# One-hot rows of one index made by ScalarE instead of VectorE, and four chunks of a step made before the search's comparisons

## Chip, cores and metric

One Trainium2 chip, one of its cores. The metric is the device time of one launch in microseconds (us). Engines are called PE (TensorE), DVE (VectorE), ACT (ScalarE), POOL (GpSimd) and SP (the engine that issues most transfers).

## What is computed

The reference is a small transformer layer: patch tokens and text tokens are joined, a linear attention with a second-order feature map is added, and then a product-key feed-forward layer with 8 heads and 8 experts per head out of 128 x 128 is added. The part that matters here is the last one:

```python
sub_scores = jnp.einsum('nhcf,hcef->nhce', qh, keys)
s, idx = jax.lax.top_k(sub_scores, K)
all_scores = (s[:, :, 0, :, None] + s[:, :, 1, None, :]).reshape(-1, H, K * K)
all_idx = (idx[:, :, 0, :, None] * E + idx[:, :, 1, None, :]).reshape(-1, H, K * K)
best_s, best_pos = jax.lax.top_k(all_scores, K)
indices = jnp.take_along_axis(all_idx, best_pos, axis=-1)
w_down = w_down_embed[indices]
w_up = w_up_embed[indices]
x = jnp.einsum('nd,nhkd->nhk', q_tok, w_down)
x = jax.nn.gelu(x)
vals = x * jax.nn.softmax(best_s, axis=-1)
out = jnp.einsum('nhk,nhkd->nd', vals, w_up)
```

Each token picks 64 rows (8 heads, 8 experts) of two tables of 16,384 rows.

## The kernel before, in words

Tokens are worked in 18 tiles of 128. Two tiles are patches; the sixteen others are the images' texts, in six groups of three (the last group has one). In each group the first tile is **dense** and the other two are **gathered**. A gathered tile fetches its 64 rows per token by 64 indirect transfers of POOL (`gather`); they are used one tile later, in four quarters of 16 rows each: DVE makes dot products (`dots`), ACT the gelu (`gelu`), DVE the factors (`factors`), ACT scales 16 rows (`scale_up`, L446), PE sums them (`sum_up`, L920). A dense tile instead goes over the whole tables: a matrix of weights (token by expert) is built, products of all table rows with the token are made (`products`, L954, and `gelu_dense`, L465), multiplied by the weights (`weigh`, L703), and summed over the other table (`sums`, L965).

The weight matrix of a dense tile comes from one-hot rows. Its 64 token pairs are handled in 16 **chunks** of four. For each of a chunk's four columns, `one_hots` on DVE makes two tiles of 128 x 128: `hot_i` (1 where the row number equals the first index, L691) and `hot_w` (the softmax weight where it equals the second index, L692). PE multiplies them (`weights`, L941, 16 matmul records per chunk) into the PSUM tile `A`, and ACT copies the result out with two copies (`copy_weights`, L455). The one-hot rows have four buffers (`HOTS_BUF`), so chunk s waits for PE to have read chunk s-4 (`s_wgt_p`); PE's chunk s waits for the copies of chunk s-2 (`s_wgt`), since `A` is used in two halves.

The engines run their own programs in the order in which they are written, with semaphores between them. Each tile is one `step`: ACT squares the attention scores (L500, L503, signals `s_sq`), DVE adds and masks (L739, signals `s_p`), PE makes the attention output (L1029), DVE divides (L757 to L759, `s_on`), PE and ACT transpose (L1036, L510), PE projects (L1038), DVE adds the residual (L775) and normalizes, PE makes the search's scores (L1053, L1054), and DVE searches (`search`: L633 and L636 on the scores, L653 and L657 on the candidate sums, then the comparisons L661 to L666), which ends in the indices (L802) and in `dif` (L670), which ACT exponentiates (L531).

The work of another tile is put between these at numbered **places** 0 to 7, by tables of counts written out by hand: `HOTS` for `one_hots`, `WEIGHTS` for `weights` and `copy_weights`, `PRODUCTS`, `WEIGHED` and `SUM` for the others. The first list of `HOTS` and `WEIGHTS` is for the first gathered step of a group (j = 0, chunks 0 to 11), the second for the second (j = 1, chunks 12 to 15). On DVE, place 0 stands before the wait for `s_sq`, 1 after `s_on`, 2 after the token is normalized, 4 after the first part of the search, 5 before the candidates' indices (L657), 6 after the comparisons. The weight chunks of a group use the scalars that ACT copies at the end of the dense step (L540). The last group has no gathered steps: its 16 chunks, products and sums stand between the six last quarters (`LAST`), chunks 0 to 7 with the first and 8 to 15 with the second. PE does not start on the scores of a step (L1006) before the chunks made so far are copied out of `A`, and from place 4 on it waits for the search's first part (`s_topk`).

Of the kernel before, what the change touches and what calls it, by code (L numbers as in the profile page):

```python
# [27 lines left out]
ACT = mybir.ActivationFunctionType  # L28
# [32 lines left out]
CP = 4  # L61
CHUNKS = P // 2 // CP
WBUF = 8
WBUF_FREE = 5
HOTS_BUF = 4
# [3 lines left out]
def program(nc, patches, txt, tok_w, tok_b, w_q, w_kv, w_out, wq_ffn, bq, keys, table,  # L69
            down_t, up_t, out):  # L70
    ctx = ExitStack()
    with ctx:
# [6 lines left out]
        def sem(name):  # L79
            return ctx.enter_context(nc.semaphore(name))  # L80
# [8 lines left out]
        bias = sb("bias", [P, 2 * PH])  # L89
# [8 lines left out]
        number = sb("number", [P, P])  # L98
# [115 lines left out]
        s_lots, s_lots_p, s_scal = sem("s_lots"), sem("s_lots_p"), sem("s_scal")  # L214
        s_skip, s_resd, s_outd = sem("s_skip"), sem("s_resd"), sem("s_outd")
        s_hot, s_wgt_p, s_wgt = sem("s_hot"), sem("s_wgt_p"), sem("s_wgt")
        s_prod_p, s_gelu, s_weighed = sem("s_prod_p"), sem("s_gelu"), sem("s_weighed")
        s_table = [sem(f"s_table{n}") for n in range(WBUF)]
        s_sum_p = sem("s_sum_p")
# [25 lines left out]
        def quarters(i, j):  # L245

            if j == 0:
                return [(tile(i - 1, 0), 0, 2), (tile(i - 1, 0), 0, 3), (tile(i - 1, 1), 1, 0)]
            return [(tile(i - 1, 1), 1, q) for q in (1, 2, 3)]
# [161 lines left out]
                gather(t)  # L411

        WEIGHTS = [[2, 2, 2, 2, 0, 1, 2, 1], [2, 2, 0, 0, 0, 0, 0, 0]]
        HOTS = [[2, 3, 3, 0, 2, 1, 1, 0], [3, 1, 0, 0, 0, 0, 0, 0]]
        PRODUCTS = [0, 3, 6, 2, 9, 4, 3, 5]
        WEIGHED = [0, 2, 7, 0, 6, 6, 5, 6]
        SUM = [5, 4, 5, 0, 7, 0, 2, 9]
# [12 lines left out]
        def _(act):  # L430
# [5 lines left out]
            def gelu(t, q):  # L436
                act.wait_ge(s_x, t * QUARTERS + (q + 1))
                nc.scalar.activation(g[:, q * CH:(q + 1) * CH], x[:, q * CH:(q + 1) * CH],
                                     ACT.Gelu_apprx_tanh).then_inc(s_g, 1)

            def scale_up(t, q, first=0, last=CH):

                act.wait_ge(s_vals, t * QUARTERS + (q + 1))
                for k in range(q * CH + first, q * CH + last):
                    up = rows[:, k, D:2 * D]
                    ins = nc.scalar.activation(up, up, ACT.Copy, scale=vals[:, k:k + 1])  # L446
                    if k % 4 == 3:
                        ins.then_inc(s_scaled, 1)

            def copy_weights(i, chunks):  # L450

# [39 lines left out]
                act.wait_ge(s_v_p, f + 1)  # L491
                nc.scalar.copy(va[:, :, 0:DH], B[:, 0:P].rearrange("p (h j) -> p h j", j=DH)).then_inc(s_v, 1)

            def step(f, three, patch=None, dense=None, work=nothing, ahead=None):

                if three[0]:
                    gelu(three[0][0], three[0][2])

                act.wait_ge(s_s_p, f + 1)
                ins = nc.scalar.activation(pT[:].rearrange("p (l g) n -> p l (g n)", g=HG), A[:, :, 0:HG * P],  # L500
# [46 lines left out]
            def gathered_step(i, j):  # L547
                f = i * GROUP + 3 + j
                front = spread(copy_weights, i, WEIGHTS[j], j * sum(WEIGHTS[0]))
                back = spread(gelu_dense, i, PRODUCTS) if j else nothing  # L550

                def work(place):
                    front(place)
                    back(place)
                step(f, quarters(i, j), work=work, ahead=(f + 1, None, f - 1))

            act.wait_ge(s_fold, 1)
            nc.scalar.copy(mt[:].rearrange("p c n -> p (c n)"), A[:].rearrange("p a n -> p (a n)")).then_inc(s_fold_c, 1)
# [8 lines left out]
            for n, (t, j, q) in enumerate(LAST):  # L567
                gelu(t, q)
                if n < 2:
                    copy_weights(i, range(n * CHUNKS // 2, (n + 1) * CHUNKS // 2))  # L570
                elif n < 4:
                    gelu_dense(i, range((n - 2) * SLICES // 2, (n - 1) * SLICES // 2))
                scale_up(t, q)

        @block.vector
        def _(dve):
# [103 lines left out]
            def one_hots(i, chunks):  # L680

                for s in chunks:
                    if s == 0:
                        dve.wait_ge(s_scal, i + 1)
                    if i * CHUNKS + s >= HOTS_BUF:

                        dve.wait_ge(s_wgt_p, i * CHUNKS + (s - HOTS_BUF + 1))
                    buf = s % HOTS_BUF
                    for n in range(CP):
                        i_of, j_of, w_of = (scal[:, a, CP * s + n:CP * s + n + 1] for a in range(3))  # L690
                        nc.vector.tensor_scalar(hot_i[:, buf, n, :], number[:], i_of, None, ALU.is_equal)  # L691
                        last = nc.vector.tensor_scalar(hot_w[:, buf, n, :], number[:], j_of, w_of, ALU.is_equal,  # L692
                                                       ALU.mult)
                    last.then_inc(s_hot, 1)
# [191 lines left out]
        def _(pe):  # L886
# [44 lines left out]
            def weights(i, chunks):  # L931

                for s in chunks:
                    pe.wait_ge(s_hot, i * CHUNKS + (s + 1))
                    if s >= 2:
                        pe.wait_ge(s_wgt, i * CHUNKS + (s - 1))
                    buf = s % HOTS_BUF
                    for n in range(CP):
                        for h in range(2):
                            r = slice(h * NK, (h + 1) * NK)  # L940
                            last = mm(A[:, 2 * (s % 2) + h, n * P:(n + 1) * P], hot_i[r, buf, n, :],  # L941
                                      hot_w[r, buf, n, :], start=True, stop=True)
                    last.then_inc(s_wgt_p, 1)
# [213 lines left out]
```

## Time and profile before

| | us |
|---|---|
| median of 3 runs | 1185.55 |
| lowest, highest | 1179.95, 1188.3 |
| the profiled execution | 1188.47 |
| its span, first to last instruction | 1186.7 |
| PE busy | 959.8 (81%) |
| DVE busy | 918.9 (77%) |
| ACT busy | 554.0 (47%) |
| POOL busy | 799.8 (67%) |

All rows below come from the profiled execution. Times in a timeline are from the start of the span, so the durations of a stage can be read as differences. A row's busy time can overlap the next row's by a tenth or two of a microsecond, since instructions of an engine are pipelined: how often an engine starts one more of a kind is read from a run of them, not from the duration of one.

### The profile page before, as it was taken

To read this page: it belongs to the slowest core of one execution; us is meant where nothing else is said; L and a number is where in the kernel's file an instruction comes from. 1 tells how busy PE (TensorE), PEld (TensorE's weight loads), DVE (VectorE), ACT (ScalarE), POOL (GpSimd) and SP (SyncE) were. 2 spreads that over 40 slices of the span, in tenths; PEclk is the share of its full clock that TensorE was granted. 3 is DMA by queue.
4 is the path that set the end of the run, shared out by engine and by line. 5 is a ranking of instruction groups with operands and counts; after the bars stand their busy time and mean duration, and the time that the engine had idled before them with its cause. 6 is when DMAs were issued, how large, how long until landed. Compare 5 with 4: busy or idle time off the path is not lost.

```text
span 1186.7 us, 20906 instructions
## 1 busy us (share of the span) xinstructions
PE 959.8 (81%) x6361; PEld 730.6 (62%) x6361; DVE 918.9 (77%) x4795; ACT 554.0 (47%) x1427; POOL 799.8 (67%) x789
## 2 busy tenths in 40 slices
PE   6744676898976798988698977698988688987999
PEld 5423263677763677674567674467784467774777
DVE  1568889797789789679889689969688979599550
ACT  1003255566245657243756344647334565527570
POOL 1057777777777777777778776778775778775700
PEclk9956768898989799988898999789998799999999
DMA  2023343587754478745377754368764367773765
GB/s 85 2 65 98 104 149 104 154 266 247 235 151 122 136 243 262 232 147 153 98 249 250 226 184 132 98 221 270 225 191 121 105 222 257 240 238 98 246 209 154
DMA packets 98690, 207.46 MB, mean 175 GB/s; under 512 B 19473, under 2 KB 24338, under 8 KB 98578
## 3 DMA queue, kind: packets, MB, share of 16 engines
q0 software_dynamic: 36864, 100.71, 28.5%
q1 hardware_dynamic: 61138, 105.15, 26.6%
q8 instruction: 51, 0.84, 0.3%
q14 instruction: 61, 0.50, 0.1%
q10 hardware_dynamic: 576, 0.26, 0.1%
HBM read 204.87 MB, written 1.18 MB: 174 GB/s over the span
## 4 chain that ended last, share of the span: by engine, by line
PE 59%; DVE 25%; ACT 6%; issue 6%; POOL 3%; DMA 1%; ACTq 0%; DVEq 0%
PE X L954 16%; PE X L965 14%; PE ACC L920 10%; DVE stage L692 6%; PE A L941 5%; DVE stage L691 5%; PE A L1053 5%; DVE rows L607 3%; POOL rows L406 3%; DVE top_i L636 3%; ACT rows L446 2%; PE B L1029 2%; DVE top L633 1%; PE A L1054 1%; ACT gd L455 1%
## 5 line engine op out<-in xcount | busy, mean ns | idle before, releaser
L406 POOL DMA_INDIRECT rows<-in_table,idx x768 | 796.0, 1036 | 324.5 <-issue 233.3
L446 ACT ACTIVATE rows<-rows,vals 128x128 f32<-128x128 f32 x768 | 229.6, 393 | 10.5 <-DVE vals L615 10.5
L941 PE MATMUL A<-stage 64*128 64x128 f32 x1536 | 137.4, 336 | 108.7 <-issue 66.4
L954 PE MATMUL X<-q2Td,stage 128*128 128x128 f32 x1536 | 203.6, 294 | 19.6 <-ACT stage L465 19.3
L954 PEld LDWEIGHTS X<-q2Td,stage 128*128 128x128 f32 x1536 | 197.4, 207 | 30.3 <-issue 28.1
L920 PE MATMUL ACC<-rows,ident 128*128 128x512 f32 x384 | 198.6, 658 | 10.4 <-ACT rows L446 10.4
L941 PEld LDWEIGHTS A<-stage 64*128 64x128 f32 x1536 | 120.4, 235 | 127.8 <-issue 80.4
L965 PEld LDWEIGHTS X<-stage,gd 128*128 128x128 f32 x1536 | 174.8, 192 | 5.3 <-issue 5.3
L965 PE MATMUL X<-stage,gd 128*128 128x128 f32 x1536 | 176.8, 275 | 0.0
L465 ACT ACTIVATE stage<-X 128x512 f32<-128x512 f32 x192 | 114.0, 596 | 124.9 <-PE X L954 117.1
L703 DVE TENSOR_TENSOR gd<-gd,stage 128x512 f32<-128x512 f32 x192 | 125.6, 690 | 58.3 <-ACT stage L465 57.8
L607 DVE CUSTOM_DVE_ANT_0 rows<-rows,qin 128x128 f32<-128x128 f32 x768 | 167.0, 284 | 1.1 <-DMA rows<-in_table,idx 1.1
L455 ACT COPY gd<-A 128x512 f32<-128x512 f32 x192 | 101.8, 591 | 137.6 <-PE A L941 131.9
L692 DVE TENSOR_SCALAR stage<-number,scal 128x128 f32<-128x128 f32 x384 | 137.6, 359 | 0.0
L920 PEld LDWEIGHTS ACC<-rows,ident 128*128 128x128 f32 x384 | 75.9, 213 | 89.0 <-issue 75.0
L691 DVE TENSOR_SCALAR stage<-number,scal 128x128 f32<-128x128 f32 x384 | 113.4, 296 | 10.3 <-ACT scal L540 9.9
L633 DVE MAX8 top<-A 128x8 f32<-128x128 f32 x288 | 61.2, 283 | 43.6 <-PE A L1054 43.6
L636 DVE FIND_INDEX8 top_i<-top,A 128x8 uint32<-128x128 f32 x288 | 76.9, 290 | 0.0
L1053 PE MATMUL A<-mt,q2T 128*128 128x512 f32 x96 | 59.4, 704 | 7.0 <-ACT gd L455 6.3
L607 DVE DVE_READ_ACCUMULATOR2_ANT x<- 128x1 f32 x768 | 60.8, 79 | 0.0
L1029 PE MATMUL B<-va,pT 128*128 128x17 f32 x288 | 39.1, 280 | 10.3 <-DVE pT L739 10.3
L471 ACT COPY xnT<-B 128x128 f32<-128x128 f32 x18 | 4.8, 264 | 91.0 <-PE B L978 91.0
(151 smaller groups left out, 868.7 us busy)
## 6 DMA issues: line engine op xcount, KB each, us to landing
stage<-in_down_t SPq DMA_DIRECT2D x192, 256.0 KB, 4.2
stage<-in_up_t SPq DMA_DIRECT2D x192, 256.0 KB, 3.7
rows<-in_table,idx POOLq DMA_INDIRECT x768
h<-in_txt SPq DMA_DIRECT2D x16, 64.0 KB
gd<-in_patches SPq DMA_DIRECT2D x1, 768.0 KB
out<-res SPq DMA_DIRECT2D x10, 64.0 KB
gd<-in_wq_ffn SPq DMA_DIRECT2D x1, 512.0 KB, 6.0
gd<-in_keys SPq DMA_DIRECT2D x1, 512.0 KB, 6.5
```

Source lines behind the costliest of these rows:

```text
L406: nc.gpsimd.indirect_dma_start(rows[:, k, :], None, table, bass.IndirectOffsetOnAxis(ap=idx[:, j, k:k + 1], axis=0)).then_inc(s_rows[c], 16)
L446: ins = nc.scalar.activation(up, up, ACT.Copy, scale=vals[:, k:k + 1])
L465: nc.scalar.activation(act_x[:, s % GELU_BUF, :], X[:, s % 2, :], ACT.Gelu_apprx_tanh).then_inc(s_gelu, 1)
L607: last = nc.vector.tensor_tensor_reduce(rows[:, k, 0:D], rows[:, k, 0:D], qin[:, t % QIN_BUF, :], 1.0, 0.0, ALU.mult, ALU.add, x[:, k:k + 1])
L691: nc.vector.tensor_scalar(hot_i[:, buf, n, :], number[:], i_of, None, ALU.is_equal)
L692: last = nc.vector.tensor_scalar(hot_w[:, buf, n, :], number[:], j_of, w_of, ALU.is_equal, ALU.mult)
L703: nc.vector.tensor_tensor(part, part, act_x[:, s % GELU_BUF, :], ALU.mult).then_inc(s_weighed, 1)
L920: last = mm(ACC[:], ident[:], rows[:, 4 * n:4 * n + 4, D:2 * D], start=n == 0, stop=n == NK // 4 - 1)
L941: last = mm(A[:, 2 * (s % 2) + h, n * P:(n + 1) * P], hot_i[r, buf, n, :], hot_w[r, buf, n, :], start=True, stop=True)
L954: last = mm(X[:, s % 2, n * P:(n + 1) * P], w[:, n, :], q2Td[:], start=True, stop=True)
L965: last = mm(X[:, 0, 0:D], gd_j[:, s * SL + n, :], w[:, n, :], start=False, stop=s * SL + n == E - 1)
L1053: mm(A[:, a, :], inputs[:], mt[:, a // 2, (a % 2) * 512:(a % 2 + 1) * 512], start=True, stop=False)
```

## The change

`hot_i` is no longer made by DVE. ACT makes it in two stages: the square of (index minus row number), four times per chunk, and then one instruction over the chunk's 512 columns, 1 minus that square, clipped below at 0. DVE keeps `hot_w`. PE waits for both. On ACT the new function `hot_rows` is called at the places of `HOTS`; at place 0 it stands before the squaring of the attention scores, at the others ahead of `copy_weights`. It makes the squares of one chunk ahead of the clipping of the one before. In the table `HOTS`, the first gathered step's counts at the places 4, 5, 6 go from 2, 1, 1 to 2, 2, 0: chunk 11 moves from behind the comparisons to before them. In the last group ACT makes the rows two chunks ahead of its copies.

```diff
-        HOTS = [[2, 3, 3, 0, 2, 1, 1, 0], [3, 1, 0, 0, 0, 0, 0, 0]]
+        HOTS = [[2, 3, 3, 0, 2, 2, 0, 0], [3, 1, 0, 0, 0, 0, 0, 0]]
...
+            def hot_rows(i, chunks):
+
+                def squares(s):
+                    if i * CHUNKS + s >= HOTS_BUF:
+                        act.wait_ge(s_wgt_p, i * CHUNKS + (s - HOTS_BUF + 1))
+                    for n in range(CP):
+                        ins = nc.scalar.activation(hot_i[:, s % HOTS_BUF, n, :], number[:], ACT.Square, scale=-1.0,
+                                                   bias=scal[:, 0, CP * s + n:CP * s + n + 1])
+                    ins.then_inc(s_off, 1)
+
+                if len(chunks) and chunks[0] == 0:
+                    act.wait_ge(s_scal, i + 1)
+                for s in chunks:
+                    if s == chunks[0]:
+                        squares(s)
+                    if s + 1 in chunks:
+                        squares(s + 1)
+                    act.wait_ge(s_off, i * CHUNKS + (s + 1))
+                    nc.scalar.activation(hot_i[:, s % HOTS_BUF, :, :], hot_i[:, s % HOTS_BUF, :, :], ACT.Relu, scale=-1.0,
+                                         bias=1.0).then_inc(s_hot_i, 1)
...
                 if three[0]:
                     gelu(three[0][0], three[0][2])
+                hots(0)
 
                 act.wait_ge(s_s_p, f + 1)
...
                 def work(place):
+                    if place:
+                        hots(place)
                     front(place)
                     back(place)
...
                 if n < 2:
-                    copy_weights(i, range(n * CHUNKS // 2, (n + 1) * CHUNKS // 2))
+                    for s in range(n * CHUNKS // 2, (n + 1) * CHUNKS // 2, 2):
+                        hot_rows(i, range(s, s + 2))
+                        copy_weights(i, range(max(s - 2, 0), s))
+                    if n == 1:
+                        copy_weights(i, range(CHUNKS - 2, CHUNKS))
...
                     for n in range(CP):
-                        i_of, j_of, w_of = (scal[:, a, CP * s + n:CP * s + n + 1] for a in range(3))
-                        nc.vector.tensor_scalar(hot_i[:, buf, n, :], number[:], i_of, None, ALU.is_equal)
+                        j_of, w_of = (scal[:, a, CP * s + n:CP * s + n + 1] for a in range(1, 3))
...
                     pe.wait_ge(s_hot, i * CHUNKS + (s + 1))
+                    pe.wait_ge(s_hot_i, i * CHUNKS + (s + 1))
```

ACT at the start of a first gathered step, from the first quarter's gelu to the copy of the attention output (`q2T`), before:

```order
L438 ACTIVATE g<-x 128x16
L500 ACTIVATE pT<-A 128x1024
L503 ACTIVATE hit<-A 128x128
L455 COPY gd<-A 128x128x4 x4
L446 ACTIVATE rows<-rows,vals 128x128 x16
L455 COPY gd<-A 128x128x4 x4
L510 COPY q2T<-B 128x128
```

The same stretch of the changed kernel (L457 are the squares, L469 the clipping, both in the tile `stage`; the rest have moved by some lines):

```order
L439 ACTIVATE g<-x 128x16
L457 ACTIVATE stage<-number,scal 128x128 x8
L469 ACTIVATE stage<-stage 128x512 x2
L523 ACTIVATE pT<-A 128x1024
L526 ACTIVATE hit<-A 128x128
L477 COPY gd<-A 128x128x4 x4
L447 ACTIVATE rows<-rows,vals 128x128 x16
L457 ACTIVATE stage<-number,scal 128x128 x8
L469 ACTIVATE stage<-stage 128x512
L457 ACTIVATE stage<-number,scal 128x128 x4
L469 ACTIVATE stage<-stage 128x512 x2
L477 COPY gd<-A 128x128x4 x4
L533 COPY q2T<-B 128x128
```

Two chunks' rows now stand ahead of the squaring, and three chunks' rows between the 16 scaled rows and the copies of the weights.

ACT in the last group, from the scalars to the first scaled rows, before:

```order
L540 COPY scal<-B 64x192 x2
L438 ACT_TABLE_LOAD
L438 ACTIVATE g<-x 128x16
L455 COPY gd<-A 128x128x4 x16
L446 ACTIVATE rows<-rows,vals 128x128 x16
```

And in the changed kernel, the first part of the same stretch:

```order
L563 COPY scal<-B 64x192 x2
L439 ACT_TABLE_LOAD
L439 ACTIVATE g<-x 128x16
L457 ACTIVATE stage<-number,scal 128x128 x8
L469 ACTIVATE stage<-stage 128x512 x2
L457 ACTIVATE stage<-number,scal 128x128 x8
L469 ACTIVATE stage<-stage 128x512 x2
L477 COPY gd<-A 128x128x4 x4
```

The copies of eight chunks stood in one run; now each pair of chunks has eight squares and two clippings in front of an earlier pair's copies.

## Rows read from the trace of the kernel before

**Rows 1.** The page: busy time (share of the span) xinstructions of each engine.

```profile
PE 959.8 (81%) x6361; PEld 730.6 (62%) x6361; DVE 918.9 (77%) x4795; ACT 554.0 (47%) x1427; POOL 799.8 (67%) x789
```

**Rows 2.** The page's chain that ended last: shares of the span by line.

```profile
PE X L954 16%; PE X L965 14%; PE ACC L920 10%; DVE stage L692 6%; PE A L941 5%; DVE stage L691 5%; PE A L1053 5%; DVE rows L607 3%; POOL rows L406 3%; DVE top_i L636 3%; ACT rows L446 2%; PE B L1029 2%; DVE top L633 1%; PE A L1054 1%; ACT gd L455 1%
```

**Rows 3.** Busy time in stretches: a first and a second gathered step.

```profile
core 0: us, PE busy (x) PEld busy (x) DVE busy (x) ACT busy (x) POOL busy (x), PEclk, DMA share, GB/s
515.05:579.19 64.14, 46.25 (x271) 30.66 (x271) 59.07 (x328) 34.42 (x89) 48.56 (x49) 0.79 0.42 124
579.19:648.41 69.22, 60.59 (x415) 48.58 (x414) 58.29 (x266) 42.75 (x102) 54.30 (x49) 0.93 0.70 226
```

**Rows 4.** Timeline of ACT, first gathered step and next start: start, us, what, idle.

```profile
516.35 0.21 ACT L438 ACTIVATE g<-x 128x16 f32<-128x16 f32 x1
516.59 1.02 ACT L500 ACTIVATE pT<-A 128x1024 f32<-128x1024 f32 x1
...
522.14 4.79 ACT L446 ACTIVATE rows<-rows,vals 128x128 f32<-128x128 f32 x16
...
531.85 0.28 ACT L510 COPY q2T<-B 128x128 f32<-128x128 f32 x1
...
566.07 4.79 ACT L446 ACTIVATE rows<-rows,vals 128x128 f32<-128x128 f32 x16
...
577.79 0.22 ACT L438 ACTIVATE g<-x 128x16 f32<-128x16 f32 x1
580.60 1.02 ACT L500 ACTIVATE pT<-A 128x1024 f32<-128x1024 f32 x1 [2.59 <-PE A L1011]
```

**Rows 5.** Timeline of DVE, the same step.

```profile
515.07 0.29 DVE L691 TENSOR_SCALAR stage<-number,scal 128x128 f32<-128x128 f32 x1 [2.33 <-ACT scal L540]
515.27 0.34 DVE L692 TENSOR_SCALAR stage<-number,scal 128x128 f32<-128x128 f32 x1
...
518.74 0.28 DVE L827 COPY resd<-X 128x128 f32<-128x128 f32 x1
518.94 1.21 DVE L739 SCALAR_TENSOR_TENSOR pT<-pT,tri 128x1024 f32<-128x1024 f32 x1
...
533.02 0.29 DVE L775 TENSOR_TENSOR h<-h,B 128x128 f32<-128x128 f32 x1 [0.56 <-PE B L1038]
```

**Rows 6.** Timeline of PE, the same step and the next step's start.

```profile
517.83 3.30 PE L941 MATMUL A<-stage 64*128 64x128 f32 x32 [2.17 <-ACT hit L503]
...
526.82 4.02 PE L941 MATMUL A<-stage 64*128 64x128 f32 x32 [2.70 <-issue]
...
571.72 2.08 PE L941 MATMUL A<-stage 64*128 64x128 f32 x16 [6.18 <-issue]
...
579.19 0.73 PE L1006 MATMUL A<-qkT 16*128 16x128 f32 x16
...
581.84 2.06 PE L941 MATMUL A<-stage 64*128 64x128 f32 x32 [1.28 <-ACT hit L503]
...
590.07 1.57 PE L941 MATMUL A<-stage 64*128 64x128 f32 x16 [2.47 <-DVE stage L692]
```

**Rows 7.** Busy time of line L941 alone in one stretch; 0.50 is the granted clock.

```profile
526.82:530.84 4.02, 4.02 (x32) 3.57 (x32) 0.50 0.43 114
```

**Rows 8.** Timeline of ACT in the last group.

```profile
1060.87 0.22 ACT L438 ACTIVATE g<-x 128x16 f32<-128x16 f32 x1
...
1094.44 4.78 ACT L446 ACTIVATE rows<-rows,vals 128x128 f32<-128x128 f32 x16
```

**Rows 9.** Timeline of PE in the last group.

```profile
1095.77 5.40 PE L920 MATMUL ACC<-rows,ident 128*128 128x512 f32 x8 [2.34 <-ACT rows L446]
```

**Rows 10.** Timeline of ACT: copies in a run, no operand per partition.

```profile
553.63 0.27 ACT L471 COPY xnT<-B 128x128 f32<-128x128 f32 x1 [4.68 <-PE B L978]
553.79 0.22 ACT L474 COPY cur<-keep 128x32 f32<-128x32 f32 x1
...
583.05 2.05 ACT L455 COPY gd<-A 128x512 f32<-128x512 f32 x4 [1.26 <-PE A L941]
```

More of the change, by code:

```diff
@@ L216, in program @@
         s_hot, s_wgt_p, s_wgt = sem("s_hot"), sem("s_wgt_p"), sem("s_wgt")
+        s_off, s_hot_i = sem("s_off"), sem("s_hot_i")
         s_prod_p, s_gelu, s_weighed = sem("s_prod_p"), sem("s_gelu"), sem("s_weighed")
@@ L492, in project, with step @@
                 nc.scalar.copy(va[:, :, 0:DH], B[:, 0:P].rearrange("p (h j) -> p h j", j=DH)).then_inc(s_v, 1)
-            def step(f, three, patch=None, dense=None, work=nothing, ahead=None):
+            def step(f, three, patch=None, dense=None, work=nothing, ahead=None, hots=nothing):
                 if three[0]:
                     gelu(three[0][0], three[0][2])
+                hots(0)
                 act.wait_ge(s_s_p, f + 1)
@@ L550, in gathered_step @@
                 back = spread(gelu_dense, i, PRODUCTS) if j else nothing
+                hots = spread(hot_rows, i, HOTS[j], j * sum(HOTS[0]))
                 def work(place):
+                    if place:
+                        hots(place)
                     front(place)
                     back(place)
-                step(f, quarters(i, j), work=work, ahead=(f + 1, None, f - 1))
+                step(f, quarters(i, j), work=work, ahead=(f + 1, None, f - 1), hots=hots)
             act.wait_ge(s_fold, 1)
```

## The prediction

> **What bounds the kernel now.** The page's busy times come first [rows 1]: PE, DVE and POOL all stand at two thirds to four fifths of the span and ACT at less than half, so by its sum ACT looks like the engine with room. The chain that ended last says where DVE counts [rows 2]: the line that makes `hot_i` (L691) holds 5% of the span, some 59 us, and `hot_w` (L692) 6%. The busy times by stage [rows 3] say in which stage: in a group's first gathered step DVE works 59.07 of 64.14 us and PE 46.25, at a mean granted clock of 0.79; in the second one PE has 60.59 of 69.22. So the first gathered step, the start of the second, and the last group's chunks are paced by the making of one-hot rows. The question is what paces them when half of the rows come from ACT's queue, which is in order too. For that I read the timelines of ACT, DVE and PE at one group's start [rows 4 to 6] and replay them with the new instructions in their places. All five groups with gathered steps run the same program.
>
> **What the change costs and saves, per chunk.** DVE: 8 pairs of L691 and L692 run from 515.07 to 518.74 [rows 5], 0.46 us a pair, of which L691 takes 0.20 (515.07 to 515.27). A chunk's four pairs take 1.83 us; without L691, 1.04. DVE saves 0.8 us per chunk, 77 us over the 96 chunks.
>
> ACT: a square of 128 x 128 with an operand per partition has no row. The nearest is `scale_up`, the same size and also with one operand per partition: 16 in 4.79 us [rows 4], 0.29 us each. The other end is a copy of that size without such an operand, 0.16 us from start to start [rows 10]. I take 0.29. The clipping over 512 columns is priced by the copies of 512 columns: four in 2.05 us, 0.49 us each in a run and 0.6 alone [rows 10]. A chunk is 4 x 0.29 + 0.49 = 1.66 us, two are 3.33, three 4.99; 96 chunks add 159 us to ACT's 554. With the copies out of `A`, 0.98 us per chunk, ACT needs 2.64 us per chunk where DVE needed 1.83. At the low end it needs 0.16 x 4 + 0.49 + 0.98 = 2.11, still more.
>
> The Trainium skill (ScalarE: Activation LUTs, section What ACT_TABLE_LOAD costs) says that an ACTIVATE costs a fixed part plus 0.833 ns per element, that each pointer operand adds about 93 ns, and that successive ones overlap by 93. Estimated from that page a square of 128 columns comes every 294 ns with the pointer bias and every 200 ns without; the `scale_up` rows agree with the first [rows 4], and by it the sum stays as it is.
>
> **First gathered step, front.** ACT's gelu is out at 516.56 and its Square of the scores starts at 516.59 [rows 4]. Two chunks now stand between: it starts 3.3 us later, and so do `s_sq` and PE's first chunk, which had waited for exactly that (517.83, after ACT) [rows 6]. DVE makes its two chunks in 2.1 us instead of 3.7 and then waits: the masking goes from 518.94 [rows 5] to 521.15, +2.2. Here the freed DVE gains nothing.
>
> **Place 1.** ACT next copies chunks 0 and 1, scales 16 rows (4.7 us), and only then makes the three chunks 2, 3, 4 (4.99), copies 2 and 3, and turns the attention output (L510, 531.85 before [rows 4]). With PE at full clock: chunks 0 and 1 are copied at 524.4, rows scaled at 529.1, one-hots made at 534.1, copies at 536.1, so L510 is 4.2 us late. PE at half clock takes 2 us per chunk instead of 1: 32 matmuls took 4.02 us after a wait of 2.70 us [rows 6], at a granted clock of 0.50, which is 1.2 GHz [rows 7], against 2.06 us at 581.84 [rows 6]. Now PE waits over 5 us before chunks 0 and 2. Then scaling ends at 531.1, the one-hots at 536.1, chunk 3 on PE at 538.2, copied at 539.3: 7.4 us late. DVE's residual had followed the projection at 533.02 [rows 5], so it, the second normalization, chunks 4 to 7 and the search's scores are all 4.2 to 7.4 us late; DVE meanwhile stands idle. Places 2 and 4 hold three and two chunks' rows on ACT as well, but PE is then behind with the scaled rows, so I add nothing for them.
>
> **After the search's scores** DVE is the pacer again and gets 0.8 us per chunk back: 1.6 for chunks 8 and 9, of which 0.8 before PE's chunk 8. The move of chunk 11 takes away PE's wait of 6.18 us at 571.72 [rows 6]. What comes next there is ACT: it scales the last quarter's rows (566.07, 4.79 us [rows 4]), then copies chunk 11, and PE may start the next step's scores only then. With the 16 rows starting 3.3 to 6.2 us later, that is at 566.07 + 3.3 + 4.7 + 1.0 = 575.1 to 578.0, against 579.19 [rows 6]: 4.1 to 1.2 us early. The move repays part of the delay.
>
> **Second gathered step.** Before its Square ACT waits for the search's `dif`, loads two tables and makes a gelu, which ended at 578.01; then it sat idle 2.59 us until 580.60 [rows 4]. It is on time at best, and up to 2.8 us late when copy 11 is (577.7 plus the 3.1 us of exponential and table loads); three chunks (4.99) now fill and overrun that idle: Square 2.4 to 5.2 us late. PE's chunk 12 follows (581.84 before [rows 6]), at either clock: 2.4 late, or 5.2 and 2 more. Then chunk 15: its rows stand on ACT behind the copies of 12 and 13 and 16 scaled rows. Low: copies done 587.2, rows scaled 591.9, four squares and a clipping 1.8, so 593.8. High: 592.1, 596.8, 598.7. PE had started it at 590.07 [rows 6]: +3.7 to +8.6 us. From there PE runs its products nearly without gaps, so this is what a group loses. The longer waits make the half clock likely; I take **6.5 us per group, 32 us for five**.
>
> **Last group.** ACT is free at 1061.1 after the gelu and reached the second 16 scaled rows at 1094.44 [rows 8]. Its new queue up to there: 16 x 1.66 = 26.6 for the rows, 16 x 0.98 = 15.7 for copies, 4.7 for the first scaled rows, in all 47.0, plus some 0.6 of waits for the last chunks: 1108.7, so 14.3 us late. PE's sum ended at 1101.2 [rows 9] after those scaled rows, and the table's products follow it; nothing there overtakes. DVE, which saves 12.8 us, waits. I take **+14**; with the cheap square a chunk of rows costs 1.13 and it is +6.
>
> **Sum.** 1188.47 (profiled, span 1186.7) + 32 + 14 = 1234.5. The profiled execution is 2.9 us above the median of the three runs, 1185.55, so I predict 1232.
>
> **Rivals.**
> *Cheap squares.* If a square goes every 0.16 us, three chunks take 3.4 us and not 5: the front is 2.3 late instead of 3.3, place 1 about 1.5 to 4.5, and the repaid waits cover it; a group loses 0 to 2 us, the last one 6. About 1185.55 + 5 + 6 = 1197. Against it stand the 0.29 us of `scale_up` [rows 4]. Chance 0.08.
> *DVE's relief decides (faster).* In the first gathered step ACT is idle 64.14 - 34.42 = 29.7 us and needs 12 x 1.66 = 19.9 [rows 3]: by sum it fits. If the rows were ready whenever PE asks, DVE's 12 x 0.8 = 9.6 us would be gained in each of five steps; with the last group's +14 that gives 1185.55 - 48 + 14 = 1151. It decides at place 1: L510 would have to start before 531.85. Against it stands the order: rows 2 to 4 come after 16 scaled rows. Chance 0.08.
> *The move of chunk 11 balances.* The repaid wait is up to 6.18 us per group [rows 6]; were it repaid in full and the second step's front 2.4 late only, groups would lose about nothing and only the last group's 14 would stay: near 1197 again. Chance 0.08.
> *ACT late in the second step too.* Chunks 14 and 15 are copied late, and the gelus of the products wait behind; 3 us more per group at the high end of 8.6: 1185.55 + 5 x 11.6 + 14 = 1258. Chance 0.10.
> My own case gets the remaining 0.66.
>
> **How the numbers follow.** Its own range is 5 x 3.7 + 12 = 30 to 5 x 8.6 + 16 = 59: 1216 to 1245. The range wanted reaches down towards the two cases near 1197 and up into the last: 1200 to 1252. Within 1% of 1185.55, about what a measurement can tell from no change, ends at 1197.4: the two cases near there are split, half within and half above, 0.08 and 0.08, and with a margin for sizes I give 0.10 for within. Slower by over 1%: 0.81; faster 0.09.
>
> **What the profile of the changed kernel would show.** ACT's Square of the scores in a first gathered step some 3.3 us after the gelu; DVE idle before the masking; PE's third and fourth chunk waiting for the clipping on ACT, with a granted clock near 0.5; no wait for chunk 11 at the end of the search; a first gathered step with more PE and less DVE share; the last group's chunks at about 2.6 us each, ACT nearly without idle. Squares near 0.2 us, or ACT waiting for PE in front of its copies at place 1, would make the prediction wrong.

## The result, and the profile after

The changed kernel takes 1228.7 us (median of 4 runs, 1227.48 to 1232.09) beside 1183.17 us for the kernel before, measured with it: a ratio of 1.0395, 95% interval 1.0368 to 1.0421. It is 45.5 us slower; 46.5 were forecast, and the time lies inside the range.

The page of the profiled execution (span 1228.2 us, 41.5 above the one of before), its busy times, its chain by line, and the groups of the new lines (L457 the squares, L469 the clipping, L722 `hot_w`):

```profile
span 1228.2 us, 21048 instructions
...
PE 973.4 (79%) x6361; PEld 751.9 (61%) x6361; DVE 844.9 (69%) x4411; ACT 713.6 (58%) x1907; POOL 796.3 (65%) x789
...
PE X L985 15%; PE X L996 14%; PE ACC L950 10%; PE A L972 6%; PE A L1084 5%; ACT stage L457 5%; ACT rows L447 4%; DVE stage L722 3%; DVE top_i L667 3%; DVE rows L638 3%; PE B L1060 3%; ACT gd L477 2%; ACT stage L469 2%; DVE top L664 1%; PE A L1085 1%
...
L972 PE MATMUL A<-stage 64*128 64x128 f32 x1536 | 146.6, 359 | 134.8 <-ACT hit L526 66.9
...
L722 DVE TENSOR_SCALAR stage<-number,scal 128x128 f32<-128x128 f32 x384 | 104.5, 362 | 29.7 <-PE A L972 19.5
...
L457 ACT ACTIVATE stage<-number,scal 128x128 f32<-128x128 f32 x384 | 118.2, 397 | 0.0
```

Against [rows 1], DVE is 74 us less busy and ACT 160 us more: 159 were forecast. Against [rows 2], L691's 5% of the chain has gone to ACT's L457 (5%) and L469 (2%), and `hot_w` from 6% to 3%: the chain has changed engine, not got shorter. PE's matmuls of the chunks (L972) now wait 66.9 us behind ACT's second Square (L526), the instruction that signals `s_sq`. PE's idle time just before these matmuls is 134.8 us in all; in the kernel before it was 108.7:

```profile
L941 PE MATMUL A<-stage 64*128 64x128 f32 x1536 | 137.4, 336 | 108.7 <-issue 66.4
```

The copies of the scalars divide the program into an opening stretch, five groups and the last one. By line, L563 in the changed kernel and L540 before (the two numbers after the durations are the first and the last start):

```profile
L563 ACT COPY scal<-B x12: 312/314/314, 148.8 to 1086.0; 64x192 f32<-64x192 f32 x12
```

```profile
L540 ACT COPY scal<-B x12: 312/314/315, 147.8 to 1059.2; 64x192 f32<-64x192 f32 x12
```

The copies come in pairs 0.3 us apart, and the last start shown is the second of its pair. Counted from the first of a pair, the five groups took 936.8 us instead of 911.1, which is 187.4 instead of 182.2 each, and from there to the end it took 142.6 instead of 127.8. The loss is 25.7 us in five groups, 14.8 in the last, and 1 ahead of them.

The windows of the same two gathered steps as in [rows 3]; the first begins with L563, at 524.54, as that of before would with L540, at 514.40:

```profile
524.54:583.63 59.09, 42.84 (x288) 29.39 (x288) 43.99 (x241) 52.02 (x148) 34.79 (x36) 0.83 0.36 105
583.63:663.11 79.48, 65.61 (x414) 53.51 (x413) 60.64 (x288) 52.51 (x126) 61.94 (x57) 0.83 0.67 211
```

ACT is now the busiest engine of the first step, 52.0 of 59.1 us. From the scalars to the second step's end it is 138.6 us where it was 134.0 (514.40 to 648.41). ACT at the start, to be laid beside [rows 4]:

```profile
524.54 0.64 ACT L563 COPY scal<-B 64x192 f32<-64x192 f32 x2 [6.53 <-PE B L1103]
...
526.62 2.43 ACT L457 ACTIVATE stage<-number,scal 128x128 f32<-128x128 f32 x8
528.95 1.13 ACT L469 ACTIVATE stage<-stage 128x512 f32<-128x512 f32 x2
530.11 1.02 ACT L523 ACTIVATE pT<-A 128x1024 f32<-128x1024 f32 x1
...
536.14 4.78 ACT L447 ACTIVATE rows<-rows,vals 128x128 f32<-128x128 f32 x16
540.82 2.43 ACT L457 ACTIVATE stage<-number,scal 128x128 f32<-128x128 f32 x8
...
548.62 0.28 ACT L533 COPY q2T<-B 128x128 f32<-128x128 f32 x1
...
591.72 1.00 ACT L523 ACTIVATE pT<-A 128x1024 f32<-128x1024 f32 x1
```

Eight squares in 2.43 us, each lasting 0.40, are 0.29 us from start to start. The Square of the scores starts 5.6 us after the scalars, 2.2 before. PE in the same step, to be laid beside [rows 6]:

```profile
531.35 3.78 PE L972 MATMUL A<-stage 64*128 64x128 f32 x32 [5.55 <-ACT hit L526]
...
544.03 3.60 PE L972 MATMUL A<-stage 64*128 64x128 f32 x32 [4.47 <-ACT stage L469]
...
549.28 3.60 PE L950 MATMUL ACC<-rows,ident 128*128 128x512 f32 x8
...
558.64 1.10 PE L1084 MATMUL A<-mt,q2T 128*128 128x512 f32 x2 [1.25 <-ACT gd L477]
...
583.63 0.73 PE L1037 MATMUL A<-qkT 16*128 16x128 f32 x16
...
592.93 3.78 PE L972 MATMUL A<-stage 64*128 64x128 f32 x32 [7.94 <-ACT hit L526]
...
604.44 2.08 PE L972 MATMUL A<-stage 64*128 64x128 f32 x16 [1.28 <-issue]
```

Its waits for the first chunks went from 2.17 to 5.55 us and from 1.28 to 7.94 us; the wait of 6.18 us for chunk 11 is gone. DVE waits at its masking (L769):

```profile
531.33 1.23 DVE L769 SCALAR_TENSOR_TENSOR pT<-pT,tri 128x1024 f32<-128x1024 f32 x1 [3.78 <-ACT hit L526]
```

The last group, ACT from its gelu to the second 16 scaled rows, beside [rows 8]:

```profile
1087.60 0.22 ACT L439 ACTIVATE g<-x 128x16 f32<-128x16 f32 x1
1087.72 2.43 ACT L457 ACTIVATE stage<-number,scal 128x128 f32<-128x128 f32 x8
1090.05 1.13 ACT L469 ACTIVATE stage<-stage 128x512 f32<-128x512 f32 x2
...
1135.48 4.78 ACT L447 ACTIVATE rows<-rows,vals 128x128 f32<-128x128 f32 x16
```

From gelu to scaled rows it is 47.9 us, 33.6 before: +14.3, as worked out.

### The profile page after: what moved, and what is told of

Read it like the earlier page. It is cut to its first block, busy times and chain, and to the rows that moved or that the text cites. A ratio compares the mean times of both kernels' runs of the same rounds, so it can differ in the third digit from the quotient of the medians.

```text
span 1228.2 us, 21048 instructions
## 1 busy us (share of the span) xinstructions
PE 973.4 (79%) x6361; PEld 751.9 (61%) x6361; DVE 844.9 (69%) x4411; ACT 713.6 (58%) x1907; POOL 796.3 (65%) x789
## 4 chain that ended last, share of the span: by engine, by line
PE 60%; DVE 20%; ACT 17%; issue 3%; DMA 1%; ACTq 0%; DVEq 0%
PE X L985 15%; PE X L996 14%; PE ACC L950 10%; PE A L972 6%; PE A L1084 5%; ACT stage L457 5%; ACT rows L447 4%; DVE stage L722 3%; DVE top_i L667 3%; DVE rows L638 3%; PE B L1060 3%; ACT gd L477 2%; ACT stage L469 2%; DVE top L664 1%; PE A L1085 1%
## 5 line engine op out<-in xcount | busy, mean ns | idle before, releaser
L972 PE MATMUL A<-stage 64*128 64x128 f32 x1536 | 146.6, 359 | 134.8 <-ACT hit L526 66.9
L972 PEld LDWEIGHTS A<-stage 64*128 64x128 f32 x1536 | 133.4, 261 | 150.0 <-issue 71.9
L950 PE MATMUL ACC<-rows,ident 128*128 128x512 f32 x384 | 189.7, 628 | 13.2 <-ACT rows L447 12.8
L950 PEld LDWEIGHTS ACC<-rows,ident 128*128 128x128 f32 x384 | 71.1, 201 | 91.0 <-issue 71.1
L722 DVE TENSOR_SCALAR stage<-number,scal 128x128 f32<-128x128 f32 x384 | 104.5, 362 | 29.7 <-PE A L972 19.5
L457 ACT ACTIVATE stage<-number,scal 128x128 f32<-128x128 f32 x384 | 118.2, 397 | 0.0
L1060 PE MATMUL B<-va,pT 128*128 128x17 f32 x288 | 50.4, 323 | 10.3 <-DVE pT L769 10.3
L1060 PEld LDWEIGHTS B<-va,pT 128*128 128x128 f32 x288 | 51.6, 276 | 10.5 <-issue 10.5
```

Source lines behind the costliest of these rows:

```text
L457: ins = nc.scalar.activation(hot_i[:, s % HOTS_BUF, n, :], number[:], ACT.Square, scale=-1.0, bias=scal[:, 0, CP * s + n:CP * s + n + 1])
L950: last = mm(ACC[:], ident[:], rows[:, 4 * n:4 * n + 4, D:2 * D], start=n == 0, stop=n == NK // 4 - 1)
L1060: last = mm(B[:, 2 * P + h * (DH + 1):2 * P + (h + 1) * (DH + 1)], pT[:, l * HG + n, :], va[:, h, :], start=patch is not None, stop=patch ...
```

## The experiments

Each run's ratio is to the kernel before, measured with it on the same chip. The other columns come from the one profiled execution of each run. "Per group" (the mean of the five) and "last group" go from copy of the scalars to copy of the scalars and to the end of the span, as above. The two gathered steps in them end where PE starts on the next step's scores (L1006 before, L1037 in the changed kernel), also as a mean of five; the rest of a group is 48.7 or 48.8 us in every run. Where two runs have the same instructions in a stage, these columns still differ: groups by 0.4 and 0.5 us (a1 and a4, changed kernel and a3), and the last group, the same in before, a1, a3, b3, c1, c2 and c3, lies anywhere from 126.7 to 129.0. Smaller differences are not read.

| run | ratio, 95% interval | per group, us | first gathered step | second gathered step | last group, us |
|---|---|---|---|---|---|
| before | 1 | 182.2 | 64.4 | 69.1 | 127.8 |
| changed kernel | 1.0395 (1.0368 to 1.0421) | 187.4 | 59.2 | 79.5 | 142.6 |
| a1, the table's move alone | 0.9994 (0.9974 to 1.0014) | 181.3 | 57.0 | 75.6 | 128.8 |
| a2, no `hot_i` at all | 0.9525 (0.9486 to 0.9564) | 173.7 | 52.4 | 72.5 | 118.8 |
| a3, changed, last group as before | 1.0234 (1.0203 to 1.0265) | 187.8 | 59.6 | 79.5 | 129.0 |
| a4, ACT only in the last group | 1.0078 (1.0054 to 1.0102) | 181.7 | 57.0 | 76.0 | 142.5 |
| b1, place 1's rows ahead of the scaled rows | 1.0381 (1.0342 to 1.0420) | 187.2 | 60.9 | 77.6 | 142.3 |
| b2, squares without an operand per partition | 1.0193 (1.0156 to 1.0230) | 184.0 | 58.0 | 77.3 | 136.8 |
| b3, ACT makes chunks 8 to 11 | 0.9871 (0.9840 to 0.9903) | 179.0 | 55.1 | 75.2 | 126.7 |
| b4, ACT makes 5 to 12 and a third of the last group's | 0.9809 (0.9768 to 0.9850) | 177.9 | 54.4 | 74.8 | 128.0 |
| c1, ACT makes all but place 0 | 0.9826 (0.9804 to 0.9849) | 179.3 | 56.5 | 74.1 | 128.3 |
| c2, ACT makes place 0 only | 1.0244 (1.0206 to 1.0282) | 187.7 | 61.2 | 77.8 | 128.0 |
| c3, ACT makes 5 to 12 | 0.9828 (0.9805 to 0.9851) | 178.1 | 54.5 | 74.9 | 127.8 |
| c4, the Square ahead of place 0's rows | 1.0309 (1.0261 to 1.0357) | 186.0 | 60.2 | 77.1 | 142.7 |

**a1: the move alone.** In the kernel before:

```diff
-        HOTS = [[2, 3, 3, 0, 2, 1, 1, 0], [3, 1, 0, 0, 0, 0, 0, 0]]
+        HOTS = [[2, 3, 3, 0, 2, 2, 0, 0], [3, 1, 0, 0, 0, 0, 0, 0]]
```

> The kernel before with only the table's move: chunk 11 made at place 5 instead of behind the comparisons, both one-hot rows still on DVE. Theory (the engine that makes the rows sets the pace): PE's wait of 6.2 us for chunk 11 goes, but DVE's work is the same and the next step's masking waits for DVE, which still reaches it at the same time; 0 to 1 us per group, -3 us in all, about 1180. Rival (the wait was worth its length, and the changed kernel lost more through ACT than it seems): -5 to -6 us per group, about 1155.

1186.05 beside 1188.19 us, 0.9994: no difference. The theory had about 3 us less, which is too little to tell from none, and the rival's 1155 is ruled out. The windows of the same two steps, and PE at the second one:

```profile
514.08:570.65 56.57, 40.22 (x288) 26.17 (x288) 52.87 (x284) 32.09 (x88) 43.35 (x44) 0.91 0.44 130
570.65:645.87 75.22, 62.79 (x415) 50.82 (x414) 64.03 (x308) 45.54 (x106) 58.52 (x55) 0.86 0.69 220
```

```profile
570.65 0.73 PE L1006 MATMUL A<-qkT 16*128 16x128 f32 x16
...
577.12 3.78 PE L941 MATMUL A<-stage 64*128 64x128 f32 x32 [5.11 <-issue]
```

PE's scores of the next step come 8.2 us earlier, and that step takes 6.0 us longer: the wait of 6.18 us ends behind the search and another one, of 5.11 us, opens in front of chunk 12, whose rows DVE finishes at 577.0. DVE works as long as before, so PE only waits at another place. It also shows that the first step's 5.7 us gain in the changed kernel is this shift and no gain: a1 alone has 8.2 of it. The move belongs to the edit, so a1 is what the changed kernel must be laid beside to price the work given to ACT: 2.2 us more in the first gathered step and 3.9 in the second.

**a2: nobody makes `hot_i`.** The changed kernel without `hot_rows`; PE multiplies `hot_w` by itself, so the weights are not the reference's:

```diff
-                    pe.wait_ge(s_hot_i, i * CHUNKS + (s + 1))
...
-                        last = mm(A[:, 2 * (s % 2) + h, n * P:(n + 1) * P], hot_i[r, buf, n, :],
+                        last = mm(A[:, 2 * (s % 2) + h, n * P:(n + 1) * P], hot_w[r, buf, n, :],
```

> The changed kernel with hot_i made by nobody: PE multiplies hot_w by itself, so the weights are not the reference's. It prices DVE's relief without ACT's new work. Theory: DVE was the pacer in the first gathered steps and in the last group's chunks, so -10 to -13 us per group and about -10 in the last one, 60 to 70 us below before, about 1118. Rival (DVE's rows were hidden behind PE or POOL): 10 us below before at most, and the changed kernel would have had nothing to win.

1132.49 beside 1188.19 us: 55.7 below, 8.5 per group and 9.0 in the last. DVE's relief is real, if smaller than the 60 to 70 expected (10 to 13 per group). Beside a1, which has the same table, it is 7.6 per group and 10.0 in the last. The changed kernel lost all of it and 45 us more.

**a3 and a4: the two stages apart.** Both have a function that says which engine makes `hot_i` of a chunk; DVE makes the rest, and PE waits for ACT's only where ACT makes them. a3 has the condition `i < GROUPS - 1` and the last group's copies in a run as before, a4 has `i == GROUPS - 1`:

```diff
+        def on_act(i, s):
+            return i < GROUPS - 1
...
+                        if not on_act(i, s):
+                            nc.vector.tensor_scalar(hot_i[:, buf, n, :], number[:], i_of, None, ALU.is_equal)
...
+                    if on_act(i, s):
+                        pe.wait_ge(s_hot_i, made(i, s))
```

> The changed kernel with the last group's 16 chunks as before (DVE makes both rows, ACT only copies). Theory: the last group's 14.8 us come back, 1214. Rival (the loss is made of PE's half clock and of late gathers everywhere): less than 7 us come back.

> The counterpart: in the five groups with gathered steps DVE makes both rows (with the table's move), in the last group ACT makes hot_i. Theory: a1_move_only plus 14.8 us, about 1195. Rival (the losses of the groups and of the last one feed each other): far from that sum.

1215.53 and 1196.76 beside 1188.19 us, where 1214 and about 1195 were expected. The last group falls back to 129.0 us in a3 and is 142.5 in a4. The other groups take 187.8 us in a3, as in the changed kernel (187.4), and 181.7 in a4, as in a1 (181.3). The stages add up: some 14 us belong to the last group, whatever the others do.

**b1: another order in ACT's queue.** The changed kernel, with place 1's rows ahead of the scaled rows:

```diff
                 work(0)
+                hots(1)
                 if three[0]:
                     scale_up(three[0][0], three[0][2])
                 work(1)
...
-                    if place:
+                    if place > 1:
                         hots(place)
```

> The changed kernel with one thing moved in ACT's queue: the rows of place 1 stand before the 16 scaled rows instead of behind them; the amount of work is the same. Theory (it is the order in ACT's queue that makes PE wait in the gathered steps): in the first gathered step the attention copy comes some 4 us earlier, of which 2 to 3 reach the end of the step, in the second one chunk 15 no longer waits 4.7 us behind the scaled rows; 3 to 4 us per group, 15 to 20 below the changed kernel, a ratio to before near 1.025. Rival (ACT's amount of work is what counts): no gain, 1.039.

1.0381, a group 187.2 instead of 187.4 us: the 15 to 20 us expected did not come. But the two steps of a group changed in opposite ways. The second is 1.9 us shorter (77.6 against 79.5), as the theory had it for chunk 15, and the first is 1.7 us longer. So the order at place 1 does matter to each step, and its sum is nothing. PE in the first step of the same group, in which the scalars were copied at 523.79:

```profile
559.43 1.10 PE L1085 MATMUL A<-mt,q2T 128*128 128x512 f32 x2 [1.25 <-ACT gd L477]
```

The search's scores start 35.6 us after the scalars, 34.1 in the changed kernel: the 16 scaled rows now come behind the one-hot rows, and PE sums them ahead of the search.

**b2: squares without an operand per partition.** The changed kernel, with the same number for all rows, so `hot_i` is not the reference's:

```diff
-                                                   bias=scal[:, 0, CP * s + n:CP * s + n + 1])
+                                                   bias=0.0)
```

> The changed kernel with the squares' bias an immediate 0 instead of an operand per partition: hot_i is then the same for all columns and the weights are not the reference's. It prices the operand. If an operand per partition is what makes a small square cost 0.29 us, they come every 0.16 to 0.20 us, a chunk takes 0.4 us less, the last group 6 us less and each other group 1 to 2: a ratio near 1.03. Rival (the size alone sets it): 0.29 us still and 1.039.

1205.52 beside 1184.81 us, 1.0193 where about 1.03 was expected, so some 23 us below the changed kernel.

```profile
1066.50 1.69 ACT L457 ACTIVATE stage<-number 128x128 f32<-128x128 f32 x8
```

Eight squares take 1.69 us, 0.30 each, so 0.20 from start to start instead of 0.29. A chunk takes 0.37 us less, the last group 5.8, as expected, but the other groups 3.4 each where 1 to 2 were expected. With 16 chunks, 5.9 us less of ACT's work per group, more than half of it reaches the end: how long ACT takes over the rows counts there too.

**b3 and b4: rows on ACT only where it had been idle.** The same function as in a3, with `i < GROUPS - 1 and 8 <= s < 12` in b3 and `5 <= s < 13 if i < GROUPS - 1 else s % 3 == 2` in b4.

> The kernel before with the table's move, and hot_i on ACT for chunks 8 to 11 of the five groups only, where ACT stood idle before the next tile's transposed copy; all other hot_i on DVE. Theory: these rows are hidden on ACT, DVE saves 3.2 us per group where it sets the pace: 16 us below before, a ratio of 0.987. Rival (any row on ACT comes late): at or above before.

> As b3_split_8_11, and ACT also makes hot_i of chunks 5, 6, 7 (place 2, before which ACT was idle 6.9 us) and 12 (before the Square, where it was idle 2.6 us), and in the last group of every third chunk, so that DVE needs 1.56 us per chunk there on the mean and ACT no more. Theory: 3 to 4 us per group more at most, less where PE is next, and 3 to 4 in the last group: a ratio of 0.975. Rival (place 2 is PE's and the last group's copies are held up by the rows): no better than b3_split_8_11.

1168.90 and 1162.19 beside 1184.81 us: 0.9871 and 0.9809. Both are faster than the kernel before, by less than 2%. b3 came where it was expected, 0.987. But of the 3.2 us that its group is shorter than before, 0.9 are the table's move: beside a1 it is 2.3 us, where DVE makes 3.2 us less. b4 was expected at 0.975 and missed: its groups gave 1.1 us more than b3's where 3 to 4 at most were expected, and the last group, where 3 to 4 us were expected too, is at 128.0 no shorter than in runs that leave it alone. The windows of the same two steps in b3, to be laid beside those of a1:

```profile
509.51:563.60 54.09, 38.64 (x288) 24.71 (x288) 50.41 (x273) 38.85 (x108) 41.60 (x42) 0.94 0.43 128
563.60:638.08 74.48, 62.55 (x414) 50.66 (x413) 63.49 (x302) 45.39 (x106) 58.33 (x54) 0.89 0.69 220
```

Both steps are shorter than in a1, the first by 2.5 us and the second by 0.7.

**c1 and c2: which rows on ACT cost.** The same function; c1 has `i < GROUPS - 1 and s not in (0, 1, 12, 13, 14)`, c2 `i < GROUPS - 1 and s in (0, 1, 12, 13, 14)`, both with the last group as before.

> The changed kernel with the last group as before, and with both rows of the chunks at place 0 (0, 1 in the first gathered step, 12, 13, 14 in the second) on DVE; hot_i of all other chunks of the five groups on ACT. Theory A (the rows ahead of ACT's Square are what costs, since the masking and PE wait for it): nearly the whole loss of the groups goes, the first step starts 3.3 us earlier and the second one's Square no longer waits for three chunks; about 1173, a ratio of 0.99. Theory B (the rows of place 1, behind the scaled rows, cost as much): the groups lose 2 us or more each still, 1.01 or above.

> The counterpart: only the chunks at place 0 have hot_i on ACT, all others and the last group are on DVE. Theory A: the groups lose 3 to 5 us each against the table's move alone, a ratio of 1.013 to 1.02. Theory B: about half of that, below 1.01.

1165.59 and 1215.70 beside 1185.94 us, 0.9826 and 1.0244. Theory A has the direction of both, and both went further than it said (0.99, and 1.013 to 1.02). The five chunks of place 0 alone make a group 187.7 us, as long as in the changed kernel, 6.4 above a1; the eleven others make it 179.3, 2.0 below a1. Beside a1 the place 0 chunks cost 4.2 us in the first step (two chunks) and 2.2 in the second (three). With these five on ACT, the other eleven gain nothing more: the changed kernel and a3 have all sixteen there and are at 187.4 and 187.8, with a shorter first step and a longer second one than c2. ACT and PE in the second gathered step of c2:

```profile
590.05 2.43 ACT L465 ACTIVATE stage<-number,scal 128x128 f32<-128x128 f32 x8
...
595.11 1.00 ACT L531 ACTIVATE pT<-A 128x1024 f32<-128x1024 f32 x1
```

```profile
596.32 3.78 PE L979 MATMUL A<-stage 64*128 64x128 f32 x32 [8.86 <-ACT hit L534]
```

The rows of three chunks stand ahead of the Square on ACT, and PE's first chunk of the step waits 8.86 us for it, where in a1 it waited 5.11.

Place 1 was not timed by itself, but c1 holds its rows (and chunk 15's) behind the scaled rows, and its groups are shorter than a1's all the same. There the attention copy (L541) starts 20.2 us after the scalars (502.60), against 16.7 in a1.

```profile
522.85 0.28 ACT L541 COPY q2T<-B 128x128 f32<-128x128 f32 x1
```

The copy comes 3.5 us later, but DVE, which must get through places 1 and 2 as well before it can search, has six chunks' `hot_i` less to make, 4.8 us. That this is what outweighs the late copy is my reading; no run takes it apart. c3 and b4 below, which leave place 1 to DVE and put chunk 12 on ACT, have groups of 178.1 and 177.9 us beside c1's 179.3, so the rows of place 1 may still cost a little.

**c3: the split of b4 with the last group as before**, `i < GROUPS - 1 and 5 <= s < 13`.

> As b4_split_more (hot_i of chunks 5 to 12 on ACT), but with the last group wholly as before. The last group of b4_split_more was 1.2 us longer in the trace than that of b3_split_8_11, so this should be a little better than b4_split_more's 0.981: 0.980. Rival (the last group's split had helped): 0.984.

1167.36 beside 1185.94 us, 0.9828; b4 had 0.9809. 0.980 and, for the rival, 0.984 were expected. The intervals overlap, so whether a third of the last group's rows on ACT helps stays open. By their ratios c1, c3 and b4 can't be told apart.

**c4: the Square ahead of place 0's rows.** The changed kernel:

```diff
                     gelu(three[0][0], three[0][2])
-                hots(0)
...
                 ins.then_inc(s_sq, 1)
+                hots(0)
                 work(0)
```

> The changed kernel with the rows of place 0 behind ACT's Square of the scores instead of ahead of it; the amount of work is the same. Theory (what costs is ACT's time before PE's first chunk, in whatever order, since PE's own queue holds the chunks of place 0 ahead of the attention output): DVE's masking comes 3 to 5 us earlier, but PE's first chunk comes 0 to 2 us earlier at most and chunk 15 not at all; 0 to 1 us per group, a ratio of 1.035 to 1.039. Rival (it is the late Square itself): 5 us per group come back, a ratio near 1.018.

1220.15 beside 1184.06 us, 1.0309, between the two theories and nearer to the first. ACT and PE in the first step (scalars at 523.00):

```profile
525.19 1.02 ACT L522 ACTIVATE pT<-A 128x1024 f32<-128x1024 f32 x1
526.11 0.27 ACT L525 ACTIVATE hit<-A 128x128 f32<-128x128 f32 x1
526.27 2.44 ACT L457 ACTIVATE stage<-number,scal 128x128 f32<-128x128 f32 x8
```

```profile
529.37 3.79 PE L972 MATMUL A<-stage 64*128 64x128 f32 x32 [5.10 <-ACT stage L469]
```

The Square is back at 2.2 us, but PE's first chunk starts at 6.4, against 6.8 in the changed kernel, since it now waits for its rows. Of the group's loss 1.3 us come back: the first step is 1.0 us longer than in the changed kernel, the second 2.3 shorter. There chunk 15, which was expected not to move, starts 18.8 us after PE's scores of the step (600.52, the scores at 581.73), against 20.8 in the changed kernel (604.44 and 583.63). So the late Square is the smaller part of the 6.1 us that a group loses beside a1; the larger is the time in which ACT makes the first rows, in whatever order, while PE, whose queue holds these chunks next, waits.

## Why the prediction came out right, and where a step missed

The likeliest case happened: slower, by a loss in the five groups and one in the last, and the sum is 1 us off. The last group was right as it was worked out. In the groups the cause was right, but the way there was not in every step, and misses of both signs met in the sum, which is luck. The steps, one by one:

- *What ACT's work costs.* 0.29 us per square and 1.66 per chunk: measured 0.29, and 160 us in all. The rule of the Trainium skill (ScalarE: Activation LUTs, section What ACT_TABLE_LOAD costs) that each pointer operand adds about 93 ns holds here: with the pointer a square comes every 0.29 us, in b2 without it every 0.20. The low end of the working, 0.16, was too low; its two rows are copies of different sizes, and no run of equal ones.
- *The last group.* Forecast +14, measured +14.8, of which 14.3 up to the second scaled rows, where 14.3 were worked out; a3 and a4 show that it stands for itself.
- *The front.* Forecast the Square 3.3 us late and the masking 2.2: measured 3.4 (5.57 against 2.19 after the scalars) and 2.2 (6.8 against 4.5).
- *Place 1.* Forecast 4.2 to 7.4 us late for the attention copy: measured 6.6 (24.1 against 17.5), with PE's chunks before it at half clock, as at the high end. The step behind it missed: "it, the second normalization, chunks 4 to 7 and the search's scores are all 4.2 to 7.4 us late" lets the delay pass on whole. The scores are only 4.2 us late (34.1 against 29.9), so 2.4 of 6.6 were won back on the way. Before, PE had summed the scaled rows at a granted clock of 0.69 and waited 0.36 us for DVE's rows of chunk 7; in the changed kernel both are gone:

```profile
532.77:538.01 5.24, 5.24 (x11) 1.99 (x10) 4.58 (x22) 0.00 (x0) 3.86 (x4) 0.69 0.78 224
```

```profile
549.28:552.88 3.60, 3.60 (x12) 1.41 (x10) 2.98 (x16) 3.60 (x13) 0.00 (x0) 1.00 0.50 139
```

I had added PE's slow clock where a new wait came, and not taken it away where an old one's after-effect stood. And the weight laid on place 1 was too great: in c1 rows stand there and the group is 2.0 us shorter than in a1.
- *After the search's scores.* Forecast the last scaled rows of the step 3.3 to 6.2 us late, and from this the next step's scores 4.1 to 1.2 us early. The scaled rows are 1.5 us late (53.2 against 51.7 after the scalars) and the scores 5.7 early (59.1 against 64.8). The term that failed is what is won back between the search's scores and these rows: 0.9 to 1.2 us in the forecast, by DVE's relief, and 2.7 measured (from 4.2 us late to 1.5). 1.1 of it came ahead of chunk 8. The rest is mostly PE's clock again, 0.60 from chunk 8 to 10 before and 0.70 in the changed kernel:

```profile
557.51:564.83 7.32, 7.13 (x56) 6.32 (x56) 7.22 (x49) 2.73 (x5) 5.65 (x6) 0.60 0.40 114
```

```profile
570.71:576.42 5.71, 5.71 (x56) 5.14 (x56) 5.61 (x33) 3.64 (x8) 4.19 (x6) 0.70 0.40 116
```

"The move repays part of the delay" is not what a1 shows either: alone it repays 0.9 us per group, which is little beside the 0.4 by which equal groups differ. The comparison with the kernel before hid this; against a1 the changed kernel loses 6.1 us per group.
- *The second step.* Forecast the Square 2.4 to 5.2 us late: measured 1.0 (67.2 against 66.2 after the scalars), outside that range. The step that failed is "It is on time at best": ACT's gelu there had waited for the copy of chunk 11, not for the search, and came 1.4 us early (62.0 against 63.4); the idle time of 2.59 us was overrun by 2.4, as worked out. Chunk 15 was forecast 3.7 to 8.6 us late and measured 4.2 (79.9 against 75.7). It lies inside only because PE made chunks 12 and 13 at half clock, 3.78 us against 2.06, which the low end had left out: the two misses nearly cancel.
- *The sum.* Forecast 6.5 us per group, measured 5.1 on the mean of five (187.4 against 182.2); 32 + 14 against 25.7 + 14.8, with 1 more in the opening. The medians differ by 45.5 us where the two profiled spans differ by 41.5: the profiled execution of before lay above its median, as the prediction had noted. So the forecast of 46.5 is nearer to the medians than its terms are to the trace.

Of the rivals, cheap squares are ruled out by the trace (0.29) and sized by b2. That DVE's relief decides is false for the change as it stands, but a2, b3 and c1 show the relief to be there for whoever makes the rows elsewhere in time. The balance by the move is ruled out by a1, in which 0.9 us of the 6.18 are repaid. That ACT's late copies in the second step would cost 3 us more did not happen: PE's products start 4.7 us late in the group read here (81.9 against 77.2 after the scalars), and that group is 4.6 us longer.

What stays open: what rows at place 1 cost by themselves, whether the second step needs all three of its first chunks on DVE (c3 and b4 put chunk 12 on ACT at no visible cost), and why shorter squares give the groups 3.4 us each and not 1 to 2 (b2).

## What to carry to other kernels

An engine's idle share says that work fits by sum, not where: find the idle stretches in its queue by time, and give it the work whose user comes behind such a stretch. Here four to eleven of sixteen chunks on the idle engine made the kernel 1.3 to 1.8% faster (b3, c1, c3), and with the five on it that stand at the start of a step, where everything waits for that engine, it was 2.3 to 2.4% slower than before (all sixteen in a3, these five alone in c2). And when an edit changes two things, time the harmless one alone: a wait that disappears often only moves, and it hides the size of the other's loss.

## What the runs showed of the hardware that was not expected

Where PE had waited before a pair of chunks, it often made them at half clock, 1.2 GHz: after 5.55 and 7.94 us of waiting 32 matmul records took 3.78 us, and after the 2.70 us of [rows 6] 4.02, against 2.06 after 1.28 us [rows 6]. So a wait can cost more than its length:

```profile
531.35:535.06 3.71, 3.71 (x32) 3.49 (x32) 3.71 (x25) 1.07 (x2) 2.79 (x4) 0.50 0.32 94
```

```profile
581.84:583.90 2.06, 2.06 (x32) 1.86 (x32) 2.06 (x6) 0.85 (x2) 1.53 (x2) 1.00 0.37 93
```

The first is the changed kernel, the second the kernel before. Part of this was given back elsewhere, since old waits went while new ones came, but not all: the mean granted clock was 0.83 in both gathered steps of the changed kernel, against 0.79 and 0.93 [rows 3], and 0.86 over both steps of the kernel before.
